# Graph attention with a global and a self value: the row maximum in two parts, and small products moved

## What was changed

The maximum that is subtracted is taken over key tiles 0 to 27 first; the running maximum is closed after the scores of tile 29, and the scores of tiles 30 and 31 go on TensorE between the steps of that. The sums of tiles 0 to 27 are closed and stored, scaled by a factor per row. For tiles 28 to 31 the highest of all (first maximum, late maximum, global and self score) is subtracted, and their sums are added to the stored ones by VectorE. Global query, global value and the four self values come after the second tile pair of the sums, in a PSUM tile (`top`) that the sums don't use. Bias rows are read as one row each on ScalarE's queue and spread over partitions by TensorE near the start. The last part that goes query tile by query tile is four key tiles instead of six.

```diff
                 for c in range(DC):
+                    if c > 0:
+                        spread_biases()
                     pe.wait_ge(wqk_loaded[c], 16)
...
-                    keep_busy(BETWEEN[c])
+
+                keep_busy(4)
...
+                def turn_late_top():
+                    pe.wait_ge(late_steps, 2)
+                    for t in range(QT):
+                        at = slice(P * t, P * (t + 1))
+                        last = nc.tensor.transpose(across[:, at], last_top[:, 0, at], eye_sb[:])
+                    last.then_inc(late_turned, 1)
...
                 def high_in(p):
                     pe.wait_ge(hi_ready, unit(p) + 1)
                     if p == 0:
                         pe.wait_ge(ones_made, 1)
+                        pe.wait_ge(masked, NG)
...
-                for t in range(KT):
+                for t in range(FIRST + GT):
                     scores(t)
-                global_key()
-                global_query()
                 turn_top(0)
                 turn_top(1)
-                self_values(0)
-                self_values(1)
+                scores(FIRST + GT)
                 spread_top()
-                self_values(2)
-                self_values(3)
-                for g in range(NG - TAIL // GT):
+                global_key()
+                scores(FIRST + GT + 1)
+                for g in range(FIRST // GT):
                     weigh_group(g)
+                    if g == 1:
+                        global_query()
+                        global_value()
+                        for t in range(QT):
+                            self_values(t)
+                    if g == 6:
+                        turn_late_top()
+                    if g == 8:
+                        spread_late_top()
 
                 for t in range(QT):
-                    for p in range(KT - TAIL, KT):
+                    pe.wait_ge(first_taken, t + 1)
+                    for p in range(FIRST, KT):
...
-                for n in range(NG - 1):
+                for n in range(FIRST // GT):
                     mask_pair(n)
                     wide_max(n)
...
+                mask_pair(NG - 2)
                 shift_scores(0)
                 shift_scores(1)
+                mask_pair(NG - 1)
                 for u in range(NU):
                     low_weights(u)
                     if u + 2 < NU:
                         shift_scores(u + 2)
-                    if u == 6:
+                    if u == 3:
+                        dve.wait_ge(query_hi_done, 1)
+                        nc.vector.scalar_tensor_tensor(query_lo, query_ps.unsqueeze(2), SCALE, query_hi, ALU.mult, ALU.subtract).then_inc(query_lo_done, 1)
+                    if u == 5:
+                        late_max()
+                    if u == 7:
+                        late_max_of_halves()
+                    if u == 9:
+                        reduce_late()
                         weigh_rivals()
-                    if u == 10:
+                    if u == 13:
                         own_weight()
-                    if u >= NU - QT:
-                        base(u - NU + QT)
+                for t in range(QT):
+                    base(t)
+
+                def take_sums(t):
+                    dve.wait_ge(tail_done, t + 1)
+                    nc.vector.tensor_tensor(z[:, t], o_ps[:, t, 0:VW], z_first[:, t], ALU.add).then_inc(z_taken, 1)
```

More of the change, by code:

```diff
@@ L29 @@
 HIGHS = 6
-TAIL = 6
-LATER = 8
+LATE = 4
+FIRST = KT - LATE
 MT = 8
@@ L116, in build @@
         blv = sb("blv", [P, D], FP32)
-        bgv = sb("bgv", [P, D], FP32)
-        bev = sb("bev", [P, D], FP32)
+        bias = sb("bev_and_bgv_less_blv", [P, 2, D], FP32)
+        bev, bgv = bias[:, 0], bias[:, 1]
         one = sb("one", [P, 2], FP32)
@@ L296, in keep_busy, with spread_biases @@
                         nc.tensor.matmul(s_ps[:, 0, 0:D], zeros[:, 0:P], zeros[:], start=True, stop=True)
+                def spread_biases():
+                    pe.wait_ge(ones_row_made, 1)
+                    pe.wait_ge(bias_loaded, 48)
+                    for n, to in enumerate((blv_ps, bias_ps[:, 0], bias_ps[:, 1])):
+                        nc.tensor.matmul(to, ones_row[0:1], bias_rows[0:1, n], start=True, stop=True).then_inc(bias_spread, 1)
                 pe.wait_ge(zeros_made, 1)
@@ L358, in spread_top, with spread_late_top @@
                     last.then_inc(top_spread, 1)
+                def turn_late_top():
[4 more added lines that the diff above has]
+                    last.then_inc(late_turned, 1)
+                def spread_late_top():
+                    pe.wait_ge(highest_found, 1)
+                    pe.wait_ge(e_taken, QT)
+                    for t in range(QT):
+                        last = nc.tensor.transpose(late_spread[:, P * t:P * (t + 1)], highest[:, t:t + 1].broadcast_to([P, P]), eye_sb[:])
+                    last.then_inc(late_top_spread, 1)
                 def global_key():
@@ L362, in global_key @@
                     pe.wait_ge(late_loaded, 16)
-                    pe.wait_ge(masked, masks_through(KT - QT + 1))
+                    pe.wait_ge(halves_reduced, 1)
                     for j in range(DC):
                         for c in range(DC):
[L366 to L369, removed]
+                            last = nc.tensor.matmul(key_ps[:, j:j + 1], wgk[:, c, P * j:P * (j + 1)], x_wide[:, c, 0:1],
+                                                    start=(c == 0), stop=(c == DC - 1))
                     last.then_inc(g_made, 1)
@@ L378, in global_query, with global_value @@
                     last.then_inc(g_made, 1)
+                def global_value():
+                    for c in range(DC):
+                        last = nc.tensor.matmul(value_ps, x_wide[:, c], wgv[:, c], start=(c == 0), stop=(c == DC - 1))
+                    last.then_inc(g_val_ready, 1)
                 def weigh_high(p, t):
                     high = p_hi[:, p // GT % HIGHS, p % GT, P * t:P * (t + 1)]
-                    nc.tensor.matmul(o_ps[:, t, 0:VW], high, v_hi[:, p], start=(p == 0), stop=False)
+                    nc.tensor.matmul(o_ps[:, t, 0:VW], high, v_hi[:, p], start=(p in (0, FIRST)), stop=False)
                     nc.tensor.matmul(o_ps[:, t, 0:D], high, v_lo[:, p], start=False, stop=False)
                 def weigh_low(p, t):
-                    return nc.tensor.matmul(o_ps[:, t, 0:VW], p_lo[:, p, P * t:P * (t + 1)], v_hi[:, p], start=False, stop=(p == KT - 1))
+                    return nc.tensor.matmul(o_ps[:, t, 0:VW], p_lo[:, p, P * t:P * (t + 1)], v_hi[:, p], start=False, stop=(p in (FIRST - 1, KT - 1)))
                 def high_in(p):
@@ L398, in weigh_group @@
                         for t in range(QT):
-                            if p == 0:
-                                pe.wait_ge(e_taken, t + 1)
                             weigh_high(p, t)
+                    if GT * (g + 1) == FIRST:
+                        pe.wait_ge(lo_ready, unit(FIRST - 1) + 1)
+                        for t in range(QT):
+                            for p in range(GT * g, GT * (g + 1)):
+                                last = weigh_low(p, t)
+                            last.then_inc(first_done, 1)
+                        return
                     for p in range(GT * g, GT * (g + 1)):
@@ L448, in _ @@
                         last = weigh_low(p, t)
-                        if t > 0 and p == KT - TAIL + 1:
+                        if t > 0 and p == FIRST + 1:
                             turn_sums(t - 1)
@@ L491, in exponentials @@
                     g = tiles_of(u)[0] // GT
+                    if u == 0:
+                        act.wait_ge(scores_ready, FIRST)
+                    if g == 1:
+                        act.wait_ge(scores_ready, KT)
                     if g >= HIGHS:
@@ L504, in product_high @@
                     nc.scalar.activation(mm_hi[:, a], mm_ps[:, a], ACT.Copy, scale=SCALE).then_inc(mm_hi_done, 1)
+                for n, row in enumerate((blv_in, bev_in, bgv_in)):
+                    act.dma_start(bias_rows[0:1, n], row.rearrange("(a n) -> a n", a=1)).then_inc(bias_loaded, 16)
                 load(0)
@@ L532, in _ @@
                 act.wait_ge(g_made, 1)
-                nc.scalar.activation(g_key[:], key_ps[:, 0:DC], ACT.Copy).then_inc(g_taken, 1)
-                nc.scalar.activation(g_val[:], key_ps[:, 16:16 + D], ACT.Copy).then_inc(g_val_taken, 1)
+                nc.scalar.activation(g_key[:], key_ps, ACT.Copy).then_inc(g_taken, 1)
+                for u in range(5):
+                    exponentials(u)
                 act.wait_ge(g_made, 2)
                 act.wait_ge(wev_lo_done, 1)
-                nc.scalar.activation(query_hi, query_ps[:, 0:DC].unsqueeze(2), ACT.Copy, scale=SCALE).then_inc(query_hi_done, 1)
+                nc.scalar.activation(query_hi, query_ps.unsqueeze(2), ACT.Copy, scale=SCALE).then_inc(query_hi_done, 1)
@@ L538, in _ @@
+                act.wait_ge(g_val_ready, 1)
```

(62 more changed lines are left out.)

72 lines of the change are left out of this document (30 added, 42 removed).

## What the kernel has to compute

```python
lQ, lK = masked_x @ Wlq, x @ Wlk                 # x, masked_x: 4096 x 256
local  = where(adj, lQ @ lK.T / 16, -1e9)         # 4096 x 4096
gl     = (masked_x @ Wgq) @ (mean(x, 0) @ Wgk).T / 16   # one column
es     = masked_x @ Wes                           # one column
m      = maximum(max(local, 1), maximum(gl, es))
le, ge, ee = exp(local - m), exp(gl - m), exp(es - m)
den    = sum(le, 1) + ge + ee
res    = le/den @ (x @ Wlv + blv) + ge/den * (mean(x, 0) @ Wgv + bgv) + ee/den * (masked_x @ Wev + bev)
out    = layernorm(x + maximum(res, masked_x))
```

## The kernel as it stood

| what | value |
|---|---|
| time, median of 2 runs | 130.62 us (130.07 and 131.17) |
| profiled execution | 129.77 us; span of its slowest core 127.8 us |
| busy, of that span: TensorE (PE) | 115.9 us, 91% |
| VectorE (DVE) | 104.4 us, 82% |
| ScalarE (ACT) | 73.2 us, 57% |
| GpSimd (POOL) | 56.0 us, 44% |
| chain that ended last, by engine | PE 51%, DVE 29%, ACT 5%, DMA 5%, issue 5% |

### Its profile

How to read it: one execution, slowest core, us unless ns; L and a number is a source line. 1 busy time by engine, 2 the same in 40 slices (tenths; PEclk the granted TensorE clock), 3 DMA queues, 4 the chain that set the end, 5 groups by cost and what they waited for, 6 DMA issues and landing times.

```text
span 127.8 us, 1896 instructions; the slowest of 8 cores (125.5 to 127.8 us)
## 1 busy us (share of the span) xinstructions
PE 115.9 (91%) x702; PEld 102.6 (80%) x702; DVE 104.4 (82%) x131; ACT 73.2 (57%) x119; POOL 56.0 (44%) x40
## 2 busy tenths in 40 slices
PE   6999999999999999999988999999999996799710
PEld 5585688888888888887978999999999995799600
DVE  6818479999999999998546989999999999466691
ACT  4028686894497370721149797986659996344300
POOL 8400199899499783799000000099700000022450
PEclk9999999999999999999599999999999999999996
DMA  2699999859959999982000000000000000000004
GB/s 77 161 269 281 268 312 269 294 176 219 327 173 308 225 244 263 376 218 50 0 0 0 0 5 0 0 0 5 0 0 0 0 5 0 0 0 0 0 3 164
DMA packets 5736, 14.99 MB, mean 117 GB/s; under 512 B 608, under 2 KB 2272, under 8 KB 5728
## 3 DMA queue, kind: packets, MB, share of 16 engines
q1 hardware_dynamic: 5728, 14.88, 40.3%
HBM read 14.35 MB, written 0.52 MB: 116 GB/s over the span
## 4 chain that ended last, share of the span: by engine, by line
PE 51%; DVE 29%; ACT 5%; DMA 5%; issue 5%; SPq 1%; DVEq 0%
PE scores_then_sums L282 36%; DVE weights_low L739 14%; DVE scores_kept L734 11%; DMA masked_x_T<-in_mxT 5%; PE scores_then_sums L382 2%; ACT weights_high L495 2%; ACT scores_kept L496 2%; PE scores_then_sums L386 2%; PE scores_then_sums L383 2%; PE scores_then_sums L290 1%; PE top L282 1%; PE spread L290 1%; DVE masked_x_low L651 1%; SPq L236 1%; PE scores_then_sums L376 1%
## 5 line engine op out<-in xcount | busy, mean ns | idle before, releaser
L382 PE MATMUL scores_then_sums<-values_high,weights_high 128*128 128x258 f32 x128 | 32.8, 287 | 2.7 <-DVE weights_low L739 1.7
L383 PE MATMUL scores_then_sums<-values_low,weights_high 128*128 128x256 f32 x128 | 32.2, 281 | 0.0
L382 PEld LDWEIGHTS scores_then_sums<-values_high,weights_high 128*128 128x128 f32 x128 | 24.2, 189 | 3.3 <-ACT weights_high L495 2.2
L739 DVE TENSOR_TENSOR weights_low<-scores_kept,weights_high 128x1024 fp32r<-128x1024 f32 (+1 forms) x18 | 22.8, 1268 | 2.4 <-ACT scores_kept L496 2.3
L383 PEld LDWEIGHTS scores_then_sums<-values_low,weights_high 128*128 128x128 f32 x128 | 24.2, 189 | 0.0
L282 PE MATMUL scores_then_sums<-queries_high,keys_low 128*128 128x512 f32 x62 | 24.1, 389 | 0.0
L282 PE MATMUL scores_then_sums<-queries_low,keys_high 128*128 128x512 f32 x62 | 24.1, 389 | 0.0
L282 PE MATMUL scores_then_sums<-queries_high,keys_high 128*128 128x512 f32 x62 | 24.1, 389 | 0.0
L688 DVE COPY_PREDICATED scores_kept<-mask,scores_then_sums 128x1024 f32<-128x1024 uint8 x15 | 20.1, 1338 | 3.5 <-PE scores_then_sums L282 2.0
L386 PE MATMUL scores_then_sums<-values_high,weights_low 128*128 128x258 f32 x128 | 21.8, 284 | 0.1
L582 POOL TENSOR_TENSOR keys_low<-keys_staged,keys_high 128x1024 fp32r<-128x1024 f32 x7 | 16.9, 2409 | 11.3 <-ACT keys_high L465 11.3
(11 more groups left out here) (126 smaller groups left out, 149.4 us busy)
## 6 DMA issues: line engine op xcount, KB each, us to landing
keys_staged<-in_xT SPq DMA_DIRECT2D x8, 512.0 KB, 6.1
values_staged<-in_x_keys SPq DMA_DIRECT2D x8, 512.0 KB, 8.4
mask<-in_mask SPq DMA_DIRECT2D x3, 512.0 KB, 4.1
global_weights<-in_wlate SPq DMA_DIRECT2D x1, 768.0 KB, 9.2
wlq_wlk_T<-in_wqk SPq DMA_DIRECT2D x2, 256.0 KB, 3.8
masked_x_T<-in_mxT SPq DMA_DIRECT2D x2, 256.0 KB, 6.6
keys_staged<-in_x_rows SPq DMA_DIRECT2D x1, 512.0 KB, 5.7
keys_staged<-in_mx_rows SPq DMA_DIRECT2D x1, 512.0 KB, 8.1
```

Source lines behind the costliest of these rows:

```text
L382: nc.tensor.matmul(o_ps[:, t, 0:VW], high, v_hi[:, p], start=(p == 0), stop=False)
L383: nc.tensor.matmul(o_ps[:, t, 0:D], high, v_lo[:, p], start=False, stop=False)
L739: nc.vector.tensor_tensor(p_lo[:, span_of(u)], kept[:, span_of(u)], high_of(u), ALU.subtract).then_inc(lo_ready, 1)
```

## Measured

New time over old: 1.0332, so slower.

The changed kernel takes 135.06 us (median of 11 runs, 132.94 to 139.17); the kernel before, run beside it, 130.4 us (10 runs, 129.66 to 132.07). The ratio is 1.0332, with a 95% interval of 1.0269 to 1.0395: slower by 3.3%, where 127.9 us was forecast. The profiled execution took 135.11 us with a span of 133.1 us. Ratios and their intervals compare only executions in which no die was slower at a lower clock and which lay within 1.5% of the fastest of their kernel, while medians are of all; of the kernel with bias rows read by transfers one execution of four is left by this (130.44 us; the others took 132.7, 134.53 and 143.97), so it has no interval.

The account below looks back on a forecast made before the run. TensorE was taken to bound the second stage. Its 7 us of slack become about 4.5, less 0.2 us at the front, so the end comes 2.7 us earlier: 127.9 us, range 125.3 to 130.6.

Parts of the forecast that it names:

- The prologue was forecast 0.2 us shorter: Before the first scores: the front gets 0.2 us shorter, taken off in the sum for the end time.
- The slack of TensorE between the scores and the sums: Between the stages and in the tail: 7 us of slack in TensorE's stretch become about 4.5.
- The two-part maximum itself: Closing before the sums: starts at about 55 us, when tile 29 is done; first low weights near 61.3 instead of 68.12.
- the moved query, value and self values: In the sums, where TensorE has no room: about 4.4 us of work moves in from between the stages.
- The shorter tail: Tail of four tiles: loses about 1 us, while most of TensorE's 1.7 us of idling is removed.
- The forecast of 2.7 us: Whole kernel: the end comes 2.7 us earlier, at 127.9 us; chance of faster by over 2% 0.53.
- The rival that the prediction named: Idle place before the sums: TensorE's clock falls again, VectorE bounds the second stage, about 131.5 us; chance of slower 0.06.

## Review

### Why the prediction was wrong

The main cause is the way the bias rows are spread. Three products of one row stand in the prologue (the products before the first scores) where two full-height idle products stood, and on about half of the cores TensorE stays at its lower level (1.2 GHz) until 13 us or later, as the durations show: three such products take 2.92 us instead of 1.56, every product around them twice its time, and the first scores start 3 to 5 us late. The slowest of eight cores sets the time, and in each of the three executions traced with one-row products there, three or four cores were late by this much; on the 32 cores traced with full-height idle products in that place, no first score came later than 14.8 us. With three one-row products of zeros put into the kernel before, and nothing else, it took 133.12 us against 130.57 (ratio 1.0189). In the changed kernel one small VectorE operation, which joins the two half maxima, was often held up as well. With that operation made a reduction and the bias products kept, the kernel took 133.69 us (ratio to before 1.0305, interval 1.0174 to 1.0437); with the bias rows read by transfers over all partitions in place of the products as well, it took 129.62 us (0.9973). So the bias handling is worth about 3.3%, of which products of one row alone were shown to make 1.9%. The rest was not told apart by a run; a candidate is GpSimd's addition of a bias row, which the change brought forward to the first low weights, where one of those took 2.55 us instead of 0.69. The trace with the reduction and the bias products fits it: from the first score to the end, the two cores on which neither of the first two low weights was held took 113.3 and 113.4 us, the other six 113.7 to 114.6.

The Trainium skill (TensorE: Matmul & The Clock Gate, What's actually happening) says that the lower clock is the default and that activity releases it. The trace agrees, since all kernels begin at double durations (2.93 us for the first six records of idle products, where eight later take 1.89), and shows that one-row products did not do on those cores what full-height ones did.

Point by point:

- The prologue was forecast 0.2 us shorter. This is the step that failed. The exchange of two idle products for three bias products stands in its sum as that small gain, without a row, and TensorE's clock in the prologue has no term; the prologue became 3.3 to 5.3 us longer on four of eight cores, some 1 us of the 5.3 by a later transfer of the weights. On the slowest core this is the whole loss: from its first score to its end it took 114.3 us, and the slowest core before 114.4.
- The slack of TensorE between the scores and the sums was put at some 7 us, from the slowest core alone. There scores and sums were 9.9 us apart, since its clock fell in that stretch; on six of the eight cores the gap was 8.3 to 8.6 us in the same trace. That took about 1.5 us off what could be won on most cores.
- The two-part maximum itself worked as forecast. The first low weights were expected at 61.3 us; without bias products and with the joining operation a reduction they started at 60.9 to 61.5 us on all cores. TensorE is the bound in the sums: the moved query, value and self values lengthened them, from first to last product, from 51.3 us to 54.9 on six cores of the changed kernel (forecast: about 3.6 us more, from 4.4 us of moved work and 0.9 us of transposes less 1.7 us of idling). They took 55.8 us or more where GpSimd held up a VectorE operation in them: on the other two cores, and on all cores of the kernel without bias products. The shorter tail cost 1 us: from the last sum to the end of the core 9.9 to 10.0 us instead of 8.9 to 9.0.
- So gain and cost of the restructuring nearly cancel. From the first score to the end, the six cores before whose clock did not fall took 112.7 to 113.1 us, and the four least disturbed cores of the changed kernel (two as it is, two with the reduction) 113.1 to 113.4; only against the two cores before whose clock fell between the stages (114.3 and 114.4 us) is about 1 us won. The whole kernel without bias products and with the reduction has the ratio 0.9973, its interval from 0.9934 to 1.0012, with one small operation still held up by GpSimd. The forecast of 2.7 us was too high even without the prologue.
- Not foreseen: an earlier closing meets GpSimd at work. The joining of the half maxima, 0.17 us on seven cores before (0.51 on one), took up to 1.84 us in the changed kernel and 2.19 us with the bias products moved, and on core 3 it ended within 0.02 us of a GpSimd addition; as a reduction it took 0.17 us. On four cores TensorE's spread transposes then waited 1.1 to 1.4 us. With the bias rows read by transfers, another such operation, twelve elements per partition, took 1.52 to 1.57 us on all eight cores beside GpSimd's additions, and 0.17 us in the changed kernel. The Trainium skill (SBUF — State Buffer, SBUF: two separate sides) says that a VectorE operation with two SBUF inputs and a GpSimd operation that reads SBUF share one port pair, which whoever starts first holds for its whole instruction. The trace agrees: the form with two inputs ended with GpSimd's instruction, the form with one was not held. The price of the held joining operation, 0.8 us (130.44 against 129.62 us), rests on one run on one side, and with the bias products kept the ratios of 1.0332 and 1.0305 are not told apart.
- The rival that the prediction named, a fall of the clock at the idle place before the sums, did occur on one core of the traced execution, behind a wait of 1.1 us for the joining operation: its granted clock was 0.71 and 0.72 in 58 to 61 and 61 to 64 us. That core was not the slowest, and VectorE did not become the bound of the second stage: on the slowest core TensorE was busy for all of 80 to 90 and of 100 to 110 us. In nine of the 13 executions of the changed kernel some core had a mean granted clock below 0.96; with the joining operation a reduction, none of 14 (four with the bias products, ten without) had a core below 0.977. Where the clock fell in the executions that were not traced stays open.

### What to carry to other kernels

Products that only fill time can be what brings TensorE's clock up: before replacing them, read in the prologue of every core when durations halve, and try the replacement alone. On several cores, take a gap from all of them and not from the slowest alone. And where work moves to an earlier time, look at what GpSimd does then: a tiny VectorE operation with two SBUF inputs can cost nearly a whole GpSimd instruction (up to 2.19 us here) if the path goes through it.

### What was not expected of the hardware

- Products of one row take as long as full-height ones (1.56 us for three, against 1.53 for three of full height, both at the upper level), yet on two of eight cores a fall of the clock followed them when they stood behind tile 0. On one of these the granted clock was 1.00 until 19 us and 0.50 in 19 to 22 us, while TensorE was busy for 3.91 of the 4 us from 14 us and for all of the time after.
- The granted clock read 1.00 from the start although durations were those of the lower level (on the slowest core until after 14 us); until the clock had risen once, only durations told the prologue's story.
- A VectorE operation with two inputs on four elements per partition took up to 2.19 us beside GpSimd and 0.17 us without it.
